# Centring the output and down weights of an attention and MoE layer on TensorE instead of ScalarE

## The diff under test

WO, the shared down weights and the experts' down weights are stored in DRAM with their blocks transposed, so that each block can be the stationary operand of a product with the centring matrix (identity minus 1/128), which is in SBUF already. TensorE multiplies the ten blocks in three parts of 4, 4 and 2 blocks (they were 4, 3 and 3) into bank A, and ScalarE copies each part to SBUF as one operation. The next part waits for that copy. The stages stand in TensorE's list where three `warm` products stood, right before `reduce_pe.0.0`; in ScalarE's list the copies stand after `take_v.1.1`, and `row_means` and `centre_rows` are gone.

```diff
-BLOCK_PARTS = ((0, 4), (4, 7), (7, BLOCKS))
+BLOCK_PARTS = ((0, 4), (4, 8), (8, BLOCKS))
...
     pe="""
-        project_qk.1.1 project_v.1.0 project_v.1.1 prefix.0.0.0 prefix.0.0.1 prefix.0.1.0 prefix.0.1.1 warm.1
-        warm.1 warm.1 reduce_pe.0.0 prefix.1.0.0 prefix.1.1.0 prefix.1.0.1 warm.1 turn_ret.0.0 turn_ret.0.1
+        project_qk.1.1 project_v.1.0 project_v.1.1 prefix.0.0.0 prefix.0.0.1 prefix.0.1.0 prefix.0.1.1
+        centre_rows.0 centre_rows.1 centre_rows.2 reduce_pe.0.0 prefix.1.0.0 prefix.1.1.0 prefix.1.0.1 warm.1 turn_ret.0.0 turn_ret.0.1
...
     act="""
-        sqrt_table.0 take_wqk take_v.0.0 take_v.0.1 row_means.0 take_qk.1.0 take_qk.1.1 centre_rows.0 take_v.1.0
-        take_v.1.1 row_means.1 row_means.2 centre_rows.1 up_high.0 head_square.0.0 head_square.0.1 up_high.1
+        sqrt_table.0 take_wqk take_v.0.0 take_v.0.1 take_qk.1.0 take_qk.1.1 take_v.1.0
+        take_v.1.1 take_rows.0 take_rows.1 take_rows.2 up_high.0 head_square.0.0 head_square.0.1 up_high.1
         head_root.0 gate_high.0 take_sel take_ret.0.0 take_ret.0.1 var_y.0.0 var_y.0.1 y_root.0.0 y_root.0.1
         var_x1.0.0 var_x1.0.1 ln2_root.0.0 ln2_root.0.1 gate_high.1 head_square.1.0 head_square.1.1
-        centre_rows.2 silu_table silu.0.0 silu.0.1 tanh.0 softmax.0 silu.0.2 silu.0.3 take_ret.1.0 take_ret.1.1
+        silu_table silu.0.0 silu.0.1 tanh.0 softmax.0 silu.0.2 silu.0.3 take_ret.1.0 take_ret.1.1
...
+            def centre_rows(i):
+
+                if i == 0:
+                    pe.wait_ge(sems["ld_downs"], 16)
+                    pe.wait_ge(sems["wqk_sb"], 1)
+                else:
+                    pe.wait_ge(sems["rows_done"], i)
+                first, last = BLOCK_PARTS[i]
+                for k in range(first, last):
+                    m = mm(bank_a[:, tile(k - first)], d_in[:, tile(k)], centre, start=True, stop=True)
+                m.then_inc(sems["rows_ps"], 1)
+
             def turn_ret(b, r):
...
-                    pe.wait_ge(sems["wqk_sb"], 1)
+                    pe.wait_ge(sems["rows_done"], len(BLOCK_PARTS))
...
             def project_out(b, r):
                 pe.wait_ge(sems["rett_sb"], upto("rett_sb", b, out_of(bank_turn, b, r)))
-                pe.wait_ge(sems["rows_done"], 1)
+                pe.wait_ge(sems["rows_done"], len(BLOCK_PARTS))
...
-            def row_means(i):
-                if i == 0:
-                    act.wait_ge(sems["ld_downs"], 16)
-                for k in range(*BLOCK_PARTS[i]):
-                    m = activate(row_scrap[:, tile(k)], d_in[:, tile(k)], Copy, scale=-1.0 / D,
-                                 accum_out=row_mean[:, k:k + 1])
-                m.then_inc(sems["rows_mean"], 1)
-
-            def centre_rows(i):
-                act.wait_ge(sems["rows_mean"], i + 1)
-                for k in range(*BLOCK_PARTS[i]):
-                    m = activate(d_centred[:, tile(k)], d_in[:, tile(k)], Identity, bias=row_mean[:, k:k + 1])
-                m.then_inc(sems["rows_done"], 1)
-
+            def take_rows(i):
+                act.wait_ge(sems["rows_ps"], i + 1)
+                first, last = BLOCK_PARTS[i]
+                activate(d_centred[:, first * D:last * D], bank_a[:, 0:(last - first) * D], Copy
+                         ).then_inc(sems["rows_done"], 1)
...
-    down = np.asarray(L0_ffn_down_proj).reshape(PAIRS, P, D).transpose(1, 0, 2).reshape(P, PAIRS * D)
+    down = np.asarray(L0_ffn_down_proj).transpose(2, 0, 1).reshape(D, E * F)
...
-        "downs": np.concatenate([np.asarray(L0_attn_WO), np.asarray(L0_ffn_sh_down).T, down], axis=1),
+        "downs": np.concatenate([np.asarray(L0_attn_WO).T, np.asarray(L0_ffn_sh_down), down], axis=1),
```

More of the change, by code:

```diff
@@ L188, in build @@
         wv_sum = sb("wv_sum", [P, H])
-        row_mean = sb("row_mean", [P, BLOCKS])
-        row_scrap = sb("row_scrap", [P, BLOCKS * D])
         d_centred = sb("d_centred", [P, BLOCKS * D])
@@ L282, in build @@
             down_ps0=UNITS, down_ps1=UNITS, y2_var=R, x2_done=R, stored=16)
-        ONCE = ("wqk_ps", "wv_ps", "wqk_sb", "wv_sum_done", "wv_done", "rows_mean", "rows_done",
+        ONCE = ("wqk_ps", "wv_ps", "wqk_sb", "wv_sum_done", "wv_done", "rows_ps", "rows_done",
                 "gate_hi", "gate_lo", "up_hi", "up_lo", "sel_done", "zero_ready", "small_ready", "pads_ready", "sqrt_loaded",
@@ L555, in down @@
                 pe.wait_ge(*hidden_made(b, n))
-                if b == 0:
-                    pe.wait_ge(sems["rows_done"], [n + 1 < last for _, last in BLOCK_PARTS].index(True) + 1)
                 if n == 0:
@@ L569, in _ @@
             run(dict(warm=warm, centre_wqk=centre_wqk, centre_wv=centre_wv, project_qk=project_qk, project_v=project_v,
-                     prefix=prefix, reduce_pe=reduce_pe, turn_ret=turn_ret, project_out=project_out, turn_xm=turn_xm,
+                     prefix=prefix, reduce_pe=reduce_pe, centre_rows=centre_rows, turn_ret=turn_ret, project_out=project_out, turn_xm=turn_xm,
                      route=route, turn_comb=turn_comb, gate=gate, up=up, spread=spread, down=down), STAGES["pe"])
@@ L714, in _ @@
             run(dict(sqrt_table=sqrt_table, silu_table=silu_table, take_wqk=take_wqk, take_qk=take_qk, take_v=take_v, head_root=head_root,
-                     y_root=y_root, ln2_root=ln2_root, y2_root=y2_root, row_means=row_means, centre_rows=centre_rows,
+                     y_root=y_root, ln2_root=ln2_root, y2_root=y2_root, take_rows=take_rows,
                      gate_high=gate_high, up_high=up_high, take_sel=take_sel, head_square=head_square, take_ret=take_ret,
```

## The computation

```python
x = x + layernorm(attn(layernorm(x)))     # x: 16 x 256 x 128
x = x + layernorm(ffn(layernorm(x)))

# attn: 16 heads of 8 channels
Q, K, V = xpos(x @ WQ), xpos(x @ WK), x @ WV
R = (Q @ K.T * decay_mask) @ V
y = group_norm(R, gamma, beta) @ WO

# ffn: 16 experts of 64 hidden channels, 128 shared ones
scores, idx = top_k(x @ router_w.T + router_bias, 2)
combine = scatter(idx, softmax(scores))
hidden = silu(x @ gate_proj) * (x @ up_proj)
out = sum_k combine[k] * (hidden[k] @ down_proj[k])
out = out + (silu(x @ sh_gate.T) * (x @ sh_up.T)) @ sh_down.T
```

## Baseline

| | us |
|---|---|
| time before, median of 3 (67.02 to 67.65) | 67.06 |
| time of the profiled execution | 66.96 |
| its span on core 6, the slowest (others 63.3 to 64.1) | 65.2 |
| busy: TensorE, VectorE, ScalarE, GpSimd | 51.1, 41.7, 38.6, 38.2 |
| rotation table loaded, on the chain of waits | 2.59 to 9.61 |
| first head sums ready for the norm of batch 0 (VectorE) | 22.14 |
| router and gate products of batch 0 begin | 35.64 |
| last down products end | about 61 |

### Its profile

The page is one execution under the profiler, slowest core; times in us unless marked ns, Lnnn a source line. Parts: engine busy times, 40 slices in busy tenths (PEclk is TensorE's granted clock), DMA queues, the critical chain, the costliest instruction groups (busy, mean ns, idle before and its releaser), DMA issues.

```text
span 65.2 us, 1195 instructions; the slowest of 8 cores (63.3 to 65.2 us)
## 1 busy us (share of the span) xinstructions
PE 51.1 (78%) x332; PEld 43.1 (66%) x332; DVE 41.7 (64%) x122; ACT 38.6 (59%) x131; POOL 38.2 (59%) x62
## 2 busy tenths in 40 slices
PE   0070399775999990599999999999999999999700
PEld 0030389420568340389989999998999999999600
DVE  0040049997999999998999893688382024265250
ACT  5311002538996158556749689995565866959620
POOL 6505000679999997199760032699538977897000
PEclk9999999999999999955899999999999999999999
DMA  0736989993000000000000000000000000000202
GB/s 0 220 92 140 304 286 326 305 338 95 1 0 0 0 0 0 0 5 0 5 10 0 0 0 0 0 0 0 5 0 10 0 0 0 0 0 10 80 1 80
DMA packets 2214, 3.77 MB, mean 58 GB/s; under 512 B 512, under 2 KB 1536, under 8 KB 2208
## 3 DMA queue, kind: packets, MB, share of 16 engines
q1 hardware_dynamic: 2208, 3.70, 18.4%
HBM read 3.43 MB, written 0.26 MB: 57 GB/s over the span
## 4 chain that ended last, share of the span: by engine, by line
PE 52%; DVE 20%; DMA 11%; issue 5%; ACT 3%; SPq 3%; POOL 2%; DVEq 0%; ACTq 0%; POOLq 0%
DMA rot<-in_rotation 11%; PE bank_a L565 6%; PE bank_s L565 5%; PE bank_c L421 5%; PE bank_s L472 4%; DVE qs L794 3%; PE bank_u L497 3%; PE bank_u L499 3%; PE bank_u L498 3%; PE bank_c L552 3%; SPq L391 3%; DVE dp L808 2%; DVE qk L774 2%; POOL ln_r L982 2%; PE bank_g L497 2%
## 5 line engine op out<-in xcount | busy, mean ns | idle before, releaser
L724 POOL TENSOR_TENSOR kv<-qk,v 128x512 f32<-128x512 f32 x6 | 6.7, 1143 | 5.9 <-ACT v L601 5.8
L457 PE MATMUL bank_s<-kv,mask 128*128 128x512 f32 x16 | 8.5, 637 | 1.7 <-POOL kv L724 1.3
L700 ACT ACTIVATE cbc<-bank_c 128x256 f32<-128x256 f32 x16 | 6.1, 383 | 4.0 <-PE bank_c L552 3.9
L945 DVE TENSOR_TENSOR hid<-bank_u,part 128x256 f32<-128x256 f32 x8 | 3.4, 425 | 7.1 <-PE bank_a L565 4.1
L1068 POOL TENSOR_TENSOR part<-sil,cbc 128x256 f32<-128x256 f32 x8 | 5.8, 731 | 1.1 <-ACT cbc L700 1.1
L1068 POOL TENSOR_TENSOR hid<-part,cbc 128x256 f32<-128x256 f32 x8 | 5.8, 734 | 0.8 <-ACT cbc L700 0.6
L457 PEld LDWEIGHTS bank_s<-kv,mask 128*128 128x128 f32 x16 | 2.5, 192 | 5.6 <-POOL kv L724 2.4
L565 PE MATMUL bank_a<-d_centred,hid 128*128 128x128 f32 x36 | 6.2, 274 | 0.0
L497 PE MATMUL bank_u<-xm_hi,w_up 128*128 128x256 f32 x18 | 5.8, 323 | 0.0
L552 PE MATMUL bank_c<-comb_t,sel 128*128 128x256 f32 x16 | 5.3, 330 | 0.0
L565 PE MATMUL bank_s<-d_centred,hid 128*128 128x128 f32 x36 | 5.3, 274 | 0.0
(11 more groups left out here) (173 smaller groups left out, 163.6 us busy)
## 6 DMA issues: line engine op xcount, KB each, us to landing
d_in<-in_downs SPq DMA_DIRECT2D x1, 640.0 KB, 7.9
g_in<-in_gates SPq DMA_DIRECT2D x1, 584.0 KB, 9.8
u_in<-in_ups SPq DMA_DIRECT2D x1, 576.0 KB, 11.0
rot<-in_rotation SPq DMA_DIRECT2D x1, 512.0 KB, 7.0
x<-in_x SPq DMA_DIRECT2D x2, 128.0 KB, 3.0
x<-in_x SPq DMA_DIRECT2D x1, 256.0 KB, 6.6
result<-x SPq DMA_DIRECT2D x2, 128.0 KB, 1.8
w_in<-in_qk SPq DMA_DIRECT2D x1, 192.0 KB, 2.6
```

The costliest lines, as they stand in the source:

```text
L457: m = mm(bank_state[h][:, :], before, kv[b][r][h][:, :], start=(r == 0), stop=(r == R - 1))
L700: activate(cbc[j][:, :], bank_c[:, 0:N], Copy).then_inc(sems["cbc_done"], 1)
L724: return engine.tensor_tensor(kv[b][r][h][:, :].rearrange("p (h u v) -> p h u v", u=DH, v=DH), k.unsqueeze(3).broadcast_to([P, HH, DH, DH] ...
L945: tt(dst[:, :], bank_up[(b * UNITS + n) % 2][:, 0:N], other[:, :], ALU.mult).then_inc(up_used(b, n)[0], 1)
```

## Measured

Slower: a run takes 0.76% more time than it did.

| | before | changed |
|---|---|---|
| time, median of 20 runs each, us | 67.11 | 67.34 |
| ratio, 95% interval | | 1.0076 (1.0043 to 1.011) |
| span of the profiled execution, slowest core, us | 65.2 (core 6) | 65.4 (core 0) |
| busy: TensorE, VectorE, ScalarE, GpSimd, us | 51.1, 41.7, 38.6, 38.2 | 52.1, 39.1, 33.9, 38.2 |
| cores whose mean granted TensorE clock is below 0.98 | 4 | 0 |

The changed kernel is slower by 0.2 to 0.5 us: the medians differ by 0.23 us, the ratio gives 0.51 us, and in a later comparison of the same two kernels on another occasion the ratio was 1.0026 (0.9991 to 1.0062), an interval that includes no difference at all. The ratio counts only executions in the fast one of the two states that a program on all cores shows, the medians count all twenty. ScalarE is busy 4.7 us less and this bought nothing.

What follows compares the result with a forecast made beforehand. The prediction took the first batch's attention chain, then TensorE issuing almost without a gap from 36.3 to 61 us, as the bound; 67.06 us plus 1.4 us at the output projection gave 68.4 us, range 67.4 to 69.3.

Steps and rivals of the forecast that it cites:

- The centring takes 4.3 us: Ahead of TensorE's reduction: three alternating parts in one bank take 4.3 us, start the reduction 3.4 us later; about 2.4 us reach VectorE.
- GpSimd's stretching of VectorE's operations: Between VectorE's addition and the normalised heads (4.34 us): later VectorE operations overlap less with GpSimd; 0.9 us of delay kept.
- What ScalarE sheds is worth nothing: On ScalarE: twenty small passes and ten accumulator reads removed, between waits or off the chain; nothing expected from them.
- ScalarE's copies ahead of the turned heads: Before the output projection: later root, then gate copy and 1.04 us selector copy, 0.70 us slack gone; about 1.4 us later.
- The clock that no longer falls: TensorE at 31 to 35 us: steadier work keeps full clock where core 6 was granted half; worth 0.3 to 0.6 us.
- the way to the other side: Stretched operations return nearly all 2.4 us and TensorE keeps full clock: near 66.8 us; chances within 1% 0.17, over 1% faster 0.09.

## Afterwards

### Why the prediction was wrong

I predicted 68.4 us, 1.4 us more; measured were 67.34 us, 0.2 to 0.5 us more. The side was right, the size was not. (67.06 + 1.4 is 68.46; I wrote 68.4.)

The main cause of the loss is that TensorE's reduction of the first heads (its half of the sum over the key channels) comes behind the centring. The three parts share one bank of PSUM and alternate with ScalarE's copies, which holds TensorE 4.14 us; VectorE waits 2.73 us for the sum on core 0, 2.17 us on most of the others. Three banks instead of one cut the 4.14 to 2.23 us and the time to 66.41 us. Products on zeros of the same length in the same place, with the centring left on ScalarE, gave 67.34 us, the time of the changed kernel. The loss came out small because the same delay fills an idle stretch of TensorE, behind which the clock had fallen in the kernel before.

- The centring takes 4.3 us and 2.4 us of it reach VectorE. Right: 4.14 us, and the first head sum came 2.42 us later in the mean of the cores.
- GpSimd's stretching of VectorE's operations gives part back, and 0.9 us stay at the normalised heads. Right: 0.90 us. The product that took 1.45 us beside GpSimd took 0.41 us behind it. The mechanism was foreseen, but I had put down the 0.9 us without a sum, so that the figure is so exact is luck.
- What ScalarE sheds is worth nothing. Right: with that alone the ratio was 1.0009 (0.998 to 1.0038).
- ScalarE's copies ahead of the turned heads make 1.4 us at the output projection out of 0.9. This step failed. ScalarE did take the turned heads 1.20 us later, but the projection came only 0.82 us later in the mean of the cores, and 0.9 us later than on the cores that had kept their full clock. TensorE's own list has a scan product between the transposes and the projection, and the projection starts 1.23 us after the first transpose. ScalarE's further 0.30 us are hidden behind that product: with the 1.04 us copy moved away ScalarE took the heads 0.42 instead of 0.72 us after the transpose, the projection still came 1.22 us after it, and the time stayed at 67.28 us. I had read the 0.70 us idle of ScalarE as its slack, and had not asked what TensorE was doing until 28.18 us, where the projection began on core 6 of the kernel before.
- The clock that no longer falls is worth 0.3 to 0.6 us. This stood only in the way to the other side, together with a full return of the delay, and counted for nothing in the sum; that was the second miss. With products on zeros, for which nothing waits, in the 2.30 us of idle TensorE of the kernel before, the clock stayed at 2.4 GHz there on all cores of the profiled execution and the time fell by 0.54 us. The changed kernel fills the same stretch, because its scan products come later, and in its profiled execution no core lost the clock in this stage.

Without the ScalarE term and with the clock the sum is about 67.1 + 0.8 - 0.5 = 67.4 us, as measured; this is hindsight, for both terms are measured ones. The 0.8 us is the difference between two kernels with a full clock, products on zeros ahead of the sum and products on zeros in the idle stretch (0.74 us by the ratios 1.0036 and 0.9925; 0.88 us by the mean of the last additions, 53.91 and 53.03 us from VectorE's first rotation). The Trainium skill, page "TensorE: Matmul & The Clock Gate", section "What's actually happening", says that the throttled state is the default and that activity releases it; here the clock fell behind 2.3 us of idleness, on four of eight cores, to the lower of its two levels, 1.2 GHz.

The gain by the clock is 0.54 us in the time, but only 0.13 us (53.16 against 53.03) in the mean of the cores of one profiled execution. The spans of all executions explain it. Over the 28 executions of the kernel before in that comparison, cores with a mean granted clock below 0.98 took 64.72 us in the mean and the others 64.06 us; the slowest core was one of the former in 27 of the 28. With the idle stretch filled, 2 of 80 cores were below 0.98 instead of 123 of 224, the mean over the cores fell by 0.36 us (64.43 to 64.07) and the slowest core by 0.64 us (65.29 to 64.65). The profiled execution of the kernel before was one in which the falls cost little. In the 20 executions of the changed kernel 5 of 160 cores were below 0.98.

What stays open is which core falls, and when: all eight cores of the kernel before had the same idle stretch, 2.29 or 2.30 us, and four of them kept their clock.

### What to carry to other kernels

Work moved to an engine that looks idle is paid at what stands behind it in that engine's list, and several parts in one bank cost the hand-over each time: give each part a bank of its own before judging the move. To say that an engine sets a step, look at the idle time of the other engine that takes part: where TensorE issues without a gap up to the step, ScalarE may be late by as much as that work hides (0.30 us here). And an idle stretch of TensorE just ahead of the chain, 2.3 us here, is worth filling with products for which nothing waits, since the clock may fall when the chain needs it; here that alone gained 0.54 us.

### What the runs showed of the hardware

I had not expected the idle stretch to matter that much at its length. With 2.30 us of idle time four of eight cores of the profiled execution fell to 1.2 GHz and stayed there for about 3 us, although TensorE was at work again before the clock fell; with 1.67 us (centring in three banks) or 0.52 us (products on zeros in the stretch) none did in the same windows. Over all executions of that comparison, cores with a mean granted clock below 0.98 were 123 of 224 in the kernel before, none of 56 with the three banks and 2 of 80 with the products on zeros. No limit on the length of an idle stretch follows from this: with three banks TensorE also had more work just ahead of the stretch, twenty passes of the centring where the kernel before has six on zeros. The scan product behind the stretch took 1.90 us at the lower level on one core and 1.02 us at the full one; from the transpose to the first residual a core needed up to 4.01 us instead of 3.05.
